# Attention and tree kernel: the weighted sums of one half of the pairs at slots 53 and 59 in place of 50, 53, 56 and 59

**Profile.** One profiled execution on the slowest core, in us unless ns is written; L12 is line 12 of the kernel. 1 busy time (PEld: TensorE's weight loads), 2 busy tenths in 40 slices (PEclk: granted clock), 3 DMA queues, 4 the chain that ended last, 5 costly groups with the idle time before them and its releaser, 6 DMA issues.

```text
span 538.3 us, 23649 instructions
## 1 busy us (share of the span) xinstructions
PE 473.5 (88%) x9075; PEld 322.5 (60%) x9075; DVE 405.8 (75%) x1468; ACT 438.3 (81%) x1226; POOL 183.5 (34%) x402
## 2 busy tenths in 40 slices
PE   1458889999999999999999999999999999999953
PEld 1334555666666666666666666666666666666643
DVE  4247677888888888888888888888888888886231
ACT  1322778899999999999999999999999999988853
POOL 6100012244334443333333443344433333233352
PEclk9998899999999999999999999999999999999985
DMA  2033333333333333333333333333333333310000
GB/s 68 29 110 92 108 116 103 93 105 104 111 110 102 95 102 112 101 101 108 103 100 104 104 108 112 112 94 101 105 110 100 104 102 105 94 54 13 12 21 19
DMA packets 59586, 49.11 MB, mean 91 GB/s; under 512 B 11090, under 2 KB 53330, under 8 KB 59474
## 3 DMA queue, kind: packets, MB, share of 16 engines
q1 hardware_dynamic: 59474, 47.60, 29.7%
HBM read 30.02 MB, written 16.78 MB: 87 GB/s over the span
## 4 chain that ended last, share of the span: by engine, by line
PE 53%; DVE 24%; issue 9%; SPq 5%; ACT 3%; DMA 3%; POOL 2%; DVEq 0%; POOLq 0%; ACTq 0%
PE misc L780 21%; PE smax L780 12%; PE pvps L780 7%; DVE mx L730 5%; PE sexp L780 5%; DVE mx L737 4%; PE misc L910 2%; DVE mx L725 2%; DVE mx L733 2%; PE misc L874 2%; SPq L361 2%; DVE onorm L765 2%; SPq L364 2%; PE misc L926 2%; DVE stats L646 2%
## 5 line engine op out<-in xcount | busy, mean ns | idle before, releaser
L600 ACT ACTIVATE probs<-sexp 128x512 f32<-128x512 f32 x320 | 192.6, 606 | 10.3 <-PE sexp L780 4.7
L780 PE MATMUL smax<-kd,qs 48*64 48x256 bf16 (+3 forms) x2048 | 126.2, 234 | 0.0
L780 PE MATMUL sexp<-qs,kd 51*64 51x256 bf16 (+3 forms) x2048 | 123.4, 231 | 0.0
L725 DVE TENSOR_REDUCE mx<-smax 128x2 f32<-128x512 f32 x128 | 86.1, 672 | 20.8 <-PE smax L780 20.4
L730 DVE TENSOR_REDUCE mx<-smax 128x2 f32<-128x384 f32 x128 | 70.5, 551 | 38.3 <-PE smax L780 38.1
L780 PE MATMUL smax<-mask,identb 64*64 64x256 bf16 (+1 forms) x640 | 89.0, 275 | 11.1 <-DMA qs<-spill 6.1
L780 PE MATMUL pvps<-probs,vaug 128*32 128x256 f32 (+3 forms) x2048 | 96.1, 305 | 0.0
L404 POOL TENSOR_TENSOR rstd<-vare,neghalf 128x2 f32<-128x2 f32 x128 | 89.1, 696 | 10.0
L780 PE MATMUL sexp<-identb,mask 64*64 64x256 bf16 (+1 forms) x640 | 87.7, 271 | 0.7 <-ACT probs L600 0.7
L780 PEld LDWEIGHTS smax<-kd,qs 48*64 48x64 bf16 x2048 | 88.0, 109 | 0.4
L780 PEld LDWEIGHTS sexp<-qs,kd 51*64 51x64 bf16 x2048 | 86.0, 107 | 0.0
(11 more groups left out here) (106 smaller groups left out, 972.7 us busy)
## 6 DMA issues: line engine op xcount, KB each, us to landing
spill<-parts SPq DMA_DIRECT2D x32, 384.0 KB, 2.7
kd<-spill SPq DMA_DIRECT2D x64, 96.0 KB
qs<-spill SPq DMA_DIRECT2D x64, 96.0 KB
xin<-in_L_attn_x_dram SPq DMA_DIRECT2D x32, 128.0 KB, 2.5
kd<-spill SPq DMA_DIRECT2D x64, 64.0 KB
qs<-spill SPq DMA_DIRECT2D x64, 64.0 KB
out_dram<-outb SPq DMA_DIRECT2D x32, 128.0 KB, 1.9
kd<-spill SPq DMA_DIRECT2D x64, 32.0 KB
```

The lines of the kernel that those rows point to most:

```text
L600: nc.scalar.activation(probs[b.two][:, n, :], sexp[n % 2][:, :], ACT.Exp, scale=float(DK) ** -0.5).then_inc(exp_done, 1)
L725: nc.vector.tensor_reduce(mx[b.two][:, first:first + 2, 3], S.rearrange("p (h t) -> p h t", h=2), AX_X, ALU.max).then_inc(max_done, 1)
L780: return nc.tensor.matmul(dst, lhsT, rhs, start=start, stop=stop, skip_group_check=True)
```

**Timings so far.**

| | before |
|---|---|
| time, median of 3 runs | 540.78 us (540.69 to 542.86) |
| time of the profiled execution | 540.08 us |
| its span | 538.3 us |
| PE busy | 473.5 us (88%) |
| ACT busy | 438.3 us (81%) |
| DVE busy | 405.8 us (75%) |
| POOL busy | 183.5 us (34%) |
| chain that ended last, by engine | PE 53%, DVE 24%, issue 9%, SPq 5%, ACT 3%, DMA 3%, POOL 2% |
| `pvps` matmuls | 2048, 96.1 us busy |

**Computes.**

```python
def attn(x, w_qkv, w_o):
    qkv = jnp.einsum('bsm,qhkm->qbhsk', x, w_qkv)
    Q, K, V = (qkv[0], qkv[1], qkv[2])
    scores = jnp.einsum('bhsk,bhtk->bhst', Q, K) / jnp.sqrt(d_k)
    scores = jnp.where(causal, scores, -jnp.inf)
    probs = jax.nn.softmax(scores, axis=-1)
    attn = jnp.einsum('bhst,bhtk->bhsk', probs, V)      # the weighted sums
    ...
    return jnp.einsum('bsd,md->bsm', attn_cat, w_o)

def ffn(x, ...):
    q = jnp.einsum('btd,ed->bte', x, Wq)
    gate = jax.nn.sigmoid(q_flat @ routers.T)
    leaf_prob = _leaf_probs(gate)                       # 256 leaves, 8 levels
    ret = leaf_prob @ leaf_values
    return jnp.einsum('btd,ed->bte', ret, Wout_w) + Wout_b

x = x + _layernorm(attn(_layernorm(x), ...))
x = x + _layernorm(ffn(_layernorm(x), ...))
```

**Patch.** The first piece of each half moves three slots later, into the slot of the second piece. Both pieces of a half are then issued back to back, first strip 0, then strips 1 to 3. The calls, the semaphores and their counts stay as they are.

```diff
-T_PV = (50, 53, 56, 59)
+T_PV = (53, 53, 59, 59)
```

**Outcome.** The kernel now needs 0.98% more time.

| | before | after |
|---|---|---|
| time, median | 541.31 us (8 runs, 540.69 to 543.77) | 547.24 us (8 runs, 544.03 to 549.13) |
| ratio | | 1.0098, 95% interval 1.0074 to 1.0122 |
| profiled execution, span | 540.08 us, 538.3 us | 548.43 us, 546.6 us |
| PE / DVE / ACT busy | 473.5 / 405.8 / 438.3 us | 471.4 / 417.1 / 434.8 us |
| PE share of the chain that ended last | 53% | 61% |

What follows compares the result with a forecast made beforehand. The prediction took a chain alternating between VectorE and TensorE as the bound. Adding 0.26 to 0.34 us per iteration, 8.3 to 10.9 us over 32 batches, cut to about 7 us, it gave 547.5 us, range 540.5 to 553 us.

Steps and rivals of the forecast that it cites:

- the place named for the cost: Slot 5, behind the transpose of `mparts`, which waits for VectorE's split: 32 weighted sums, not 24, run there on the chain.
- the second half's move is worth about nothing: Second half: the eight move from one place of a TensorE-bound stretch to a later one, for about 0.
- charged the first half's eight with their full 0.57 us: Slot 5: eight more sums take 0.57 us, adding 0.26 to 0.34 us to the chain, 8.3 to 10.9 us over 32 batches.
- took something off because units of slots 4 and 10 come earlier: Units of slots 4 and 10 come up to 0.57 us earlier; VectorE waits 0.49 us for one; about 7 us left.
- The way to the other side: Reduces released earlier let VectorE enter its stretch up to 0.3 us ahead each iteration: 535 us; faster by over 0.5%, chance 0.14.

**Why the prediction was right, and where its sum was not.**

**The main cause.** Moving the first half's eight weighted sums from slot 2 to slot 5 is what makes the full iterations longer; with the second half's move beside it a full iteration takes 14.64 us in place of 14.51. In slot 2 TensorE worked the eight off while VectorE was on its long chain (the reduces and the split of the maxima, which ends with `mparts`). In slot 5 they stand behind the transpose of `mparts`, which cannot start before VectorE has made the split, and ahead of the transpose of `onorm`, the normalised result of an older batch, on which the rest of the iteration hangs. With this half moved alone an iteration took 14.67 us and the kernel 547.93 us against 541.14. With the eight in slot 4, ahead of the transpose of `mparts`, an iteration took 14.51 us as before. Over the full iterations and the emptying of the pipeline this comes to 4.3 us of the 5.9 us by which the median time grew. The rest goes with TensorE's clock at the start and the end of the run, and why the clock differed is open.

**Slower, by about that much.** The prediction said 547.5 us, slower by over 0.5%. The change measured 547.24 us and, in a second comparison, 547.43; the ratios were 1.0098 and 1.0125. The direction and the place named for the cost both held.

**The step that the second half's move is worth about nothing** nearly held. With only the second half moved, an iteration took 14.48 us, 0.04 us less, and the time did not change measurably (ratio 0.9991, interval 0.9965 to 1.0016).

**The step that charged the first half's eight with their full 0.57 us**, so that 0.26 to 0.34 us is added to an iteration and 8.3 to 10.9 us in all, is the term that was mis-sized. Apart, the two pieces take 0.57 + 0.79 = 1.36 us. Back to back, the 32 take 1.22 us, so the eight add only 0.43 us there. By the starts in the trace before, the transpose of `onorm` then comes 305.97 + 1.22 - 307.07 = 0.12 us later, and 0.12 us was measured. The next unit of scores behind that transpose came 0.16 us later, and an iteration was 0.16 us longer with this half moved alone; why the transpose holds TensorE 0.04 us longer when it follows the sums without a pause is not shown. The run that kept both pieces in slot 5 but put the unit of scores between them shows that the seam, the place where two pieces meet, is the reason: its iteration took 14.81 us, 0.14 us more than with the pieces together, and 0.30 us over before, inside the predicted term. In the trace the cause can be followed at slot 2 before the change. The weight loads of the eight take 0.16 us, but the next job, which uses the array in another shape (128x64 in place of 128x32), is loaded only 0.57 us after the first of them:

```profile
303.04 0.16 PEld L780 LDWEIGHTS pvps<-probs,vaug 128*32 128x32 f32 x8
303.61 0.55 PEld L780 LDWEIGHTS misc<-wT,xT 128*64 128x64 f32 x16 [0.41 <-issue]
```

The Trainium skill says on the page "TensorEngine Tiling (Array Packing)", section "Key Properties", that changing the tiling mode drains TensorE. The 0.14 us of the run with the unit between agrees with that; no run here changes the mode and nothing else.

**The step that took something off because units of slots 4 and 10 come earlier** (the sum goes from 8.3 to 10.9 us down to about 7 us, so 1.3 to 3.9 us) had no such size. In the kernel with only the first half moved, the earlier unit of slot 4 gave nothing back: the 0.16 us that an iteration grew by is the cost in slot 5. The 0.04 us of the second half is what remained of its 0.14 us seam, after the projection of q and k had come so early that it depended on ScalarE's copy of `xT`.

**The total was close because two errors cancelled.** That is luck. The full iterations and the emptying pipeline cost 3.22 + 1.09 = 4.3 us (4.0 in the second pair of profiles), less than the sum of about 7 us. The start and the end of the run, which the prediction left out, gave the rest: 2.88 and 1.11 us in the first pair of profiles, 1.83 and 1.09 us in the second.

At the start the loss lies between the first and the second normalisation: 15.78 and 15.83 us after the change, 13.33 and 13.21 us before. In the three profiles of kernels whose 32 of the first half run together in slot 5, TensorE's granted clock was 0.5 from 75 to 80 us, when TensorE is on the path. In the first profile of the change the stretch of 32 took 2.36 us there instead of 1.29, and a VectorE reduce waited 2.85 us for the scores behind it instead of 0.53. Neither profile of the kernel before is slow there.

At the end, too, the difference goes with the clock, and not with slot 5. Behind the 32nd normalisation the run takes 23.9 us where the clock falls more than 5 us after it: both profiles before, the first half moved alone, the second half moved alone. It takes 25.0 us where the clock falls within 0.5 us of it: both profiles of the change, the eight in slot 4, the unit between the pieces. One job, the router projection behind that normalisation, shows it, first in the run with the first half moved alone, then in the change:

```profile
522.96 1.03 PE L780 MATMUL misc<-wg,x1T 128*128 128x256 f32 x4
522.64 1.91 PE L780 MATMUL misc<-wg,x1T 128*128 128x256 f32 x4
```

**What stays open.** Why the changed kernel has a slow stretch at 75 to 80 us is not shown. The profiles part before any moved instruction runs. At 47 us the 16 matmuls of v took 0.69 us in the four profiles with the first half's eight in slot 2 or 4, and 1.12 us in the four with them in slot 5, and in all eight the first weighted sum is later than 59 us. Before, and after the change:

```profile
47.30 0.69 PE L780 MATMUL misc<-wT,xT 128*64 128x64 f32 x16
47.75 1.12 PE L780 MATMUL misc<-wT,xT 128*64 128x64 f32 x16
```

The kernel with the eight in slot 4 was equal to the kernel before in the middle, and 0.5% slower by its start and end (1.0049, interval 1.0023 to 1.0075). So of the 1.0 to 1.2% measured, 0.7 to 0.8% (4.0 to 4.3 us) is explained by the move, and the rest by stretches whose clock differed for reasons that are not settled. The last five intervals lost 1.1 us, more than 5 times 0.12. This too belongs to the first half's move to slot 5: they took 63.82 us with it alone, 62.81 us with the eight in slot 4 and 62.65 us with the second half alone, against 62.73 us before. Two of the five intervals lost about 0.6 us each (12.35 to 12.95 us and 10.40 to 10.98 us). Why these two do is not shown.

**The way to the other side** was that reduces released earlier would let VectorE enter its own stretch up to 0.3 us ahead in each iteration, for 535 us. It did not come about. From the slot-0 reduce to the end of the split of the maxima it was 305.26 - 301.78 = 3.48 us before and 310.09 - 306.58 = 3.51 us after, and from the transpose of `onorm` to that reduce 9.22 us before and 9.20 us after. Even with the second half moved alone the iteration gained 0.04 us, not 0.3.

**What to carry to other kernels.**

A piece of work that can run anywhere within a window is free only in the stretch that another engine's chain covers, so find the instruction that ends this stretch (here the transpose that waits for VectorE's split) and keep the piece ahead of it. One slot decides it here: in slot 4 the eight cost nothing an iteration, in slot 5 they cost 0.16 us. When two pieces of the same array shape are joined, take the seam off their sum before adding it to the path, and check whether the next job can use the time, or only waits for another engine. And charge an effect of the middle only to the middle: the start and the end of this run moved by as much as 4 us together, and the cost of slot 5 does not account for that.

**What the runs showed of the hardware that was not expected.**

- Eight 128x32 matmul instructions of 256 columns and 24 shorter ones take 1.22 us in a row, and 0.57 + 0.79 us when other shapes come between: 0.14 us for one seam, the same in the first and in the second half.
- A record of the granted clock of 1.00 did not always mean full speed. In the changed kernel the q and k projection took 2.07 us at 42 and at 55 us, with a record of 1.00, and 1.10 us at 67 us. The duration of a known job tells the speed more safely than the record.
- The Trainium skill says on the page "TensorE: Matmul & The Clock Gate", section "What's actually happening", that the number of slow matmuls at the start varies from run to run of the same kernel. In all eight profiles here TensorE was still slow at 42 us (2.07 us for the projection of q and k), and at 47 us they differed by kernel (0.69 or 1.12 us for v). The place of the slow stretch at 75 to 80 us repeated between the two executions of the change (second normalisation at 91.75 and 91.66 us), while the kernel before varied more (88.87 and 89.83 us, where the slow stretch at 50 us ended at about 59 and at 63 us). With two profiles of each this is thin.
